# One joined table with sample-split gathers for the last tile, regrouped pair blocks on two queues, and a new order of steps

**Trace summary.** How to read it: one execution, slowest core, us unless ns; L and a number is a source line. 1 busy time by engine, 2 the same in 40 slices (tenths; PEclk the granted TensorE clock), 3 DMA queues, 4 the chain that set the end, 5 groups by cost and what they waited for, 6 DMA issues and landing times.

```text
span 123.4 us, 2759 instructions
## 1 busy us (share of the span) xinstructions
PE 110.9 (90%) x1147; PEld 77.1 (62%) x1152; DVE 54.6 (44%) x136; ACT 45.0 (36%) x93; POOL 72.6 (59%) x76
## 2 busy tenths in 40 slices
PE   6999999999978999988996999599549998898983
PEld 1234345545434455448994999499549997862981
DVE  1599958995949094004673030444300147010011
ACT  4799705042334051427662232145202327011021
POOL 0788788887778877777787878787877400000000
PEclk9999999999999999999999999999976999955899
DMA  3993499371626211212144512122432100200000
GB/s 82 347 373 135 135 419 368 104 230 47 215 57 198 61 45 52 62 43 64 48 89 113 119 44 69 43 61 50 96 82 56 50 5 0 39 26 17 0 0 1
DMA packets 7040, 12.48 MB, mean 101 GB/s; under 512 B 2086, under 2 KB 4458, under 8 KB 6900
## 3 DMA queue, kind: packets, MB, share of 16 engines
q1 hardware_dynamic: 4580, 7.49, 19.2%
q0 software_dynamic: 2304, 4.72, 13.9%
q10 hardware_dynamic: 144, 0.10, 0.4%
HBM read 11.42 MB, written 0.00 MB: 92 GB/s over the span
## 4 chain that ended last, share of the span: by engine, by line
PE 76%; DMA 7%; DVE 5%; SPq 5%; issue 3%; ACT 2%; ACTq 0%; DVEq 0%
PE hot_ps L352 34%; PE h_ps L430 13%; PE gram_ps L392 9%; DMA pair<-gram_sb 5%; SPq L257 5%; PE hot_ps L460 5%; PE turn_ps L368 4%; PE gram_ps L405 4%; PE hot_ps L478 2%; DVE gram_sb L271 2%; DMA h_sb<-ids_pick 2%; DVE one_hot L604 2%; PE h_ps L420 1%; PE gram_ps L490 1%; PE hot_ps L495 1%
## 5 line engine op out<-in xcount | busy, mean ns | idle before, releaser
L330 POOL DMA_INDIRECT rows<-tbl,ids_sb x72 | 72.3, 1005 | 24.5 <-issue 21.6
L352 PE MATMUL hot_ps<-one_hot,rest 128*128 128x512 bf16 x126 | 28.8, 379 | 0.2
L352 PEld LDWEIGHTS hot_ps<-one_hot,rest 128*128 128x128 bf16 x128 | 12.6, 98 | 15.4 <-issue 0.5
L430 PE MATMUL h_ps<-pair,w1p 110*128 110x128 f32 (+3 forms) x128 | 17.2, 298 | 4.0 <-DMA pair<-gram_sb 4.0
L430 PEld LDWEIGHTS h_ps<-pair,w1p 110*128 110x128 f32 (+3 forms) x128 | 16.9, 215 | 4.8 <-issue 4.7
L604 DVE TENSOR_SCALAR one_hot<-hot_ids_f 128x512 bf16<-128x512 f16 x64 | 14.8, 302 | 9.4 <-PE hot_ps L352 8.0
L534 ACT COPY vec<-hot_ps 128x512 f32<-128x512 f32 x8 | 8.5, 1062 | 28.6 <-PE hot_ps L352 28.6
L271 DVE COPY gram_sb<-gram_ps 26x208 f32<-26x208 f32 (+1 forms) x32 | 11.7, 364 | 15.9 <-PE gram_ps L392 14.2
L392 PE MATMUL gram_ps<-vec 128*64 128x52 f32 (+1 forms) x512 | 16.5, 225 | 1.3 <-issue 1.3
L392 PEld LDWEIGHTS gram_ps<-vec 128*64 128x64 f32 x512 | 15.8, 138 | 2.3 <-issue 1.7
L352 PE MATMUL hot_ps<-one_hot,table 128*128 128x512 bf16 x62 | 16.3, 410 | 0.1
(11 more groups left out here) (35 smaller groups left out, 52.5 us busy)
## 6 DMA issues: line engine op xcount, KB each, us to landing
table<-tbl SPq DMA_DIRECT2D x8, 512.0 KB, 3.8
rows<-tbl,ids_sb POOLq DMA_INDIRECT x72, 2.8
w1p<-w_pairs SPq DMA_DIRECT2D x1, 1024.0 KB, 6.4
w1d<-w_dense SPq DMA_DIRECT2D x1, 512.0 KB, 7.6
w_sb<-w SPq DMA_DIRECT2D x1, 512.0 KB
dense_sb<-dense_t SPq DMA_DIRECT2D x1, 256.0 KB, 6.8
pair<-gram_sb SPq DMA_DIRECT2D x4, 55.0 KB
pair<-gram_sb SPq DMA_DIRECT2D x4, 52.0 KB
```

The lines of the kernel that those rows point to most:

```text
L330: pool.indirect_dma_start(rows[:, t % ROWS_RING, n, :], None, tables[n], bass.IndirectOffsetOnAxis(ids_sb[:, t, n:n + 1].bitcast(U32), 0), ...
L352: mm = pe.matmul(hot_ps[:, i % 2, :], high[:, c, :], one_hot[:, i % 2, c, :], start=(n == 0 and c == 0), stop=(n == 2 and c == HOT_CHUNKS ...
L430: return pe.matmul(h1_tile(m), w1p[0:used, c, m * P:(m + 1) * P], pair[0:used, t % 2, c, :], start=False, stop=(c == CHUNKS - 1), skip_gro ...
```

**Timings so far.**

- median of 3 runs: 126.59 us (125.6 to 126.72)
- profiled execution: 125.26 us, span 123.4 us
- PE busy: 110.9 us, 90%
- POOL busy: 72.6 us, 59%, 72 gathers
- DVE busy: 54.6 us, 44%
- ACT busy: 45.0 us, 36%
- PE on the chain that ended last: 76%
- mean granted clock of PE: 0.959

**Task.**

```python
e = jnp.stack([tbl_0[ids[:, 0]], ..., tbl_25[ids[:, 25]]], axis=1)       # 512 x 26 x 128
sd = jnp.einsum('bfd,bd->bf', e, dense)
ss = jnp.einsum('bfd,bgd->bfg', e, e)
iu, ju = jnp.triu_indices(26, k=1)
z = jnp.concatenate([dense, sd, ss[:, iu, ju]], axis=1)
h = jnp.concatenate([z, dense], axis=1)                                  # 512 x 607
h = jnp.maximum(h @ W_top1 + b_top1, 0.0)                                # 512 x 512
h = jnp.maximum(h @ W_top2 + b_top2, 0.0)                                # 512 x 256
y = h @ W_top3                                                           # 512 x 1
```

**Modification.**

- The 18 gathered tables are one table `row_table`. For tiles 0 to 2 an element offset selects the table. For tile 3 the ids have the table's first row added (one addition on DVE), so that one gather takes rows of several tables for fewer samples: nine gathers of two tables by 64 samples, one more such for the second half, then four gathers of four tables by 32 samples, and four more for the last 32 samples. The number of gathers stays 72.
- A unit of products is now 32 samples in a row, and the products of tile 3 are done in stretches of 2, 1 and 1 units. `late_gram` is gone.
- The pair blocks are 16x8, 16x8, 10x10 and 10x10. For tiles 2 and 3 two of the four transfers are issued from ACT's queue.
- Layer one goes block by block, each as soon as its transfer is in.
- ORDER puts other work of PE between the products of a tile and its layer one. There are ten filler matmuls ahead of the last layer one, before it four.
- The spreads of ids contract 128 rows (119 of them zero) instead of 9, two of them ahead of the first hot table and four within it. ACT's five padding copies are spread over the hot stage, and its four clears of late slots are gone.
- The two remainders of a hot table are computed in halves. ReLU outputs are signalled one by one.

```diff
+TABLE_ROWS = {table: rows for rows, named in (
+    (12500, [0, 5, 8, 11, 18, 19, 21, 23]), (125000, [1]), (1250, [2, 4, 9, 10, 12, 16, 20, 22, 25])) for table in named}
+FIRST_ROW = [sum(TABLE_ROWS[t] for t in GATHERED[:n]) for n in range(N_GATHERED)]
...
-BLOCKS = [(0, 0, 5, EARLY), (1, 5, 12, EARLY), (2, 12, EARLY, EARLY), (3, 0, SIDE, SIDE)]
+
+
+BLOCKS = [(0, 0, 16, 18, SIDE), (1, 0, 16, 10, 18), (2, 0, 10, 0, 10), (3, 16, SIDE, 16, SIDE)]
 CHUNKS = len(BLOCKS)
...
+JOBS = [(t * P, P) for t in range(TILES)]
+LAST_JOB = len(JOBS) - 1
+SP_BLOCKS = [BLOCKS] * 2 + [[BLOCKS[0], BLOCKS[2]]] * 2
+ACT_BLOCKS = [[]] * 2 + [[BLOCKS[1], BLOCKS[3]]] * 2
...
-FIRST_WARM_UP, LAST_WARM_UP = 4, 4
-FIRST_SPREADS = 6
-
-RESULTS = [(0, TILES - 1), (TILES - 1, TILES)]
-
-
-SET_SIZES = [4, 4, 4, 2, 2, 2]
-SET_OF = [(sum(SET_SIZES[:q]), sum(SET_SIZES[:q + 1])) for q in range(len(SET_SIZES))]
-assert SET_OF[-1][1] == N_GATHERED and sum(SET_SIZES[-2:]) == LATE
-SETS = len(SET_OF)
-
+FIRST_WARM_UP = 5
+FIRST_SPREADS = 2
+
+RESULTS = [(0, 3), (3, 4)]
+
+
+
+
+def whole_tile(t):
+    return [(n, 1, t * P, P) for n in range(N_GATHERED)]
+
+
+LAST_TILE = (
+    [(n, 2, (TILES - 1) * P, HALF) for n in range(0, N_GATHERED, 2)]
+    + [(0, 2, (TILES - 1) * P + HALF, HALF)]
+    + [(n, 4, BATCH - 2 * UNIT, UNIT) for n in range(2, N_GATHERED, 4)]
+    + [(n, 4, BATCH - UNIT, UNIT) for n in range(2, N_GATHERED, 4)]
+)
+GATHERS = [whole_tile(t) for t in range(TILES - 1)] + [LAST_TILE]
+assert all(len(tile) == N_GATHERED and all(k * b == P for _, k, _, b in tile) for tile in GATHERS)
+
+
+TURN_SIZES = [[4, 4, 4, 4, 2]] * (TILES - 1) + [[4, 4, 1, 1, 4, 2, 2]]
+TURNS = [(t, sum(sizes[:q]), sum(sizes[:q + 1])) for t, sizes in enumerate(TURN_SIZES) for q in range(len(sizes))]
+HOT_TURNS = 10
+
+
...
 ORDER = [
-    ("hot", 0), ("spread", 6), ("spread", 7), ("hot", 1), ("turn", 0, 0), ("hot", 2), ("turn", 0, 1), ("hot", 3),
-    ("turn", 0, 2), ("turn", 0, 3), ("hot", 4), ("turn", 0, 4), ("turn", 0, 5), ("turn", 1, 0), ("hot", 5),
-    ("turn", 1, 1), ("hot", 6), ("turn", 1, 2), ("turn", 1, 3), ("hot", 7), ("turn", 1, 4), ("turn", 1, 5),
-    ("gram", 0), ("gram", 1), ("dense", 0), ("turn", 2, 0), ("turn", 2, 1), ("mlp1", 0), ("turn", 2, 2),
-    ("mlp2", 0), ("dense", 1), ("mlp1", 1), ("turn", 2, 3), ("turn", 2, 4), ("turn", 2, 5), ("gram", 2),
-    ("mlp2", 1), ("dense", 2), ("turn", 3, 0), ("turn", 3, 1), ("mlp1", 2), ("turn", 3, 2), ("mlp2", 2),
-    ("turn", 3, 3), ("dense", 3), ("gram", 3), ("turn", 3, 4), ("turn", 3, 5), ("early_pairs",), ("late_gram",),
-    ("mlp3", 0), ("warm",), ("mlp1", 3), ("mlp2", 3), ("mlp3", 1),
+    ("hot", 0), ("spread", 6), ("spread", 7), ("hot", 1), ("pad", 27), ("turn", 0), ("hot", 2), ("pad", 28), ("turn", 1),
+    ("hot", 3), ("pad", 29), ("turn", 2), ("hot", 4), ("pad", 30), ("turn", 3), ("hot", 5), ("pad", 31), ("turn", 4),
+    ("hot", 6), ("turn", 5), ("hot", 7), ("turn", 6), ("turn", 7), ("gram", 0, 0, 4), ("turn", 8), ("turn", 9),
+    ("dense", 0), ("gram", 1, 0, 4), ("mlp1", 0), ("turn", 10), ("dense", 1), ("mlp2", 0), ("turn", 11),
+    ("mlp1", 1), ("turn", 12), ("turn", 13), ("mlp2", 1), ("turn", 14), ("gram", 2, 0, 4), ("pairs", 2),
+    ("turn", 15), ("turn", 16), ("turn", 17), ("dense", 2), ("gram", 3, 0, 2), ("mlp1", 2), ("turn", 18), ("turn", 19),
+    ("mlp2", 2), ("gram", 3, 2, 3), ("turn", 20), ("turn", 21), ("dense", 3), ("gram", 3, 3, 4), ("pairs", 3),
+    ("mlp3", 0), ("warm", 10), ("mlp1", 3), ("mlp2", 3), ("mlp3", 1),
 ]
...
+        def pair_rows(j, c):
+            return pair[0:block_rows(BLOCKS[c]), j % 2, c, :]
+
+        def move_pairs(engine, j, blocks):
+
+            engine.wait_ge(act_pairs, UNITS * (j + 1))
+            engine.wait_ge(dve_pairs, UNITS * (j + 1))
+            if j >= 2:
+
+                engine.wait_ge(h1_high_done, j - 1)
             for block in blocks:
-                c, first, end, _ = block
-                right_first, right_end = block_rights(block)
-                engine.dma_start(pair[0:block_rows(block), t % 2, c, :],
-                                 gram_sb[first:end, t % 2, right_first:right_end, :]).then_inc(pairs_in[t][block], 16)
+                c, left, left_end, right, right_end = block
+                engine.dma_start(pair_rows(j, c), gram_sb[left:left_end, j % 2, right:right_end, :]
+                                 ).then_inc(pairs_in[j][block], 16)
...
-            for t in range(TILES - 1):
-                move_pairs(sp, t, BLOCKS, UNITS * (t + 1))
-            move_pairs(sp, TILES - 1, SP_EARLY_BLOCKS, UNITS * TILES)
-            move_pairs(sp, TILES - 1, [LATE_BLOCK], UNITS * TILES + 1)
+            for j in range(len(JOBS)):
+                move_pairs(sp, j, SP_BLOCKS[j])
...
             pool.wait_ge(ids_in, 16)
-            for t in range(TILES):
-                for q, (first, end) in enumerate(SET_OF):
-                    if t >= ROWS_RING:
-
-                        pool.wait_ge(turn_done, (t - ROWS_RING) * SETS + q + 1)
-                    for n in range(first, end):
+            for at, (t, first, end) in enumerate(TURNS):
+                if t >= ROWS_RING:
+
+                    pool.wait_ge(turn_done, sum(turn[0] <= t - ROWS_RING for turn in TURNS))
+                for n in range(first, end):
+                    if t < TILES - 1:
                         pool.indirect_dma_start(
-                            rows[:, t % ROWS_RING, n, :], None, tables[n],
+                            rows[:, t % ROWS_RING, n, :], None, row_table,
                             bass.IndirectOffsetOnAxis(ids_sb[:, t, n:n + 1].bitcast(U32), 0),
-                        ).then_inc(rows_in[t][q], 16)
+                            element_offset=FIRST_ROW[GATHERS[t][n][0]] * D,
+                        ).then_inc(rows_in[at], 16)
+                    else:
+                        if n == 0:
+                            pool.wait_ge(last_ids_set, 1)
+                        pool.indirect_dma_start(
+                            rows[:, t % ROWS_RING, n, :], None, row_table,
+                            bass.IndirectOffsetOnAxis(last_ids[:, n:n + 1].bitcast(U32), 0),
+                        ).then_inc(rows_in[at], 16)
...
-                            pe.wait_ge(ready[n], i + 1)
+                        elif c % HALF_CHUNKS == 0:
+                            pe.wait_ge(ready[n], HALVES * i + c // HALF_CHUNKS + 1)
                         mm = pe.matmul(hot_ps[:, i % 2, :], high[:, c, :], one_hot[:, i % 2, c, :],
                                        start=(n == 0 and c == 0), stop=(n == 2 and c == HOT_CHUNKS - 1))
+                    if i == 0 and n == 0:
+                        for spread_next in range(FIRST_SPREADS, 6):
+                            spread(spread_next)
...
+            def gram(t, first, end):
+
+                turned(pe, turns_before(t * P + end * UNIT))
                 if t == 0:
                     pe.wait_ge(hot_out, N_HOT)
                     pe.wait_ge(dense_set, 1)
-                    pe.wait_ge(pad_set, 1)
-                side = EARLY if t == TILES - 1 else SIDE
-                for u in range(UNITS):
+                    pe.wait_ge(pad_set, QUAD - SLOTS)
+                for u in range(first, end):
...
-            def late_gram():
-
-                turned(pe, TILES * SETS)
-                grams_read(TILES * UNITS - 1)
-                for g in range(P // 4):
-                    for half in range(2):
-                        at = gram_first(TILES - 1, 0, half) + 2 * g
-                        mm = pe.matmul(gram_ps[2 * QUAD * half:2 * QUAD * (half + 1), gram_slot(TILES, 0),
-                                               g * 2 * LATE:(g + 1) * 2 * LATE],
-                                       vec[:, at:at + 2, :].rearrange("d b s -> d (b s)"),
-                                       vec[:, at:at + 2, 1 + EARLY:SLOTS], start=True, stop=True)
-                mm.then_inc(gram_done, 1)
...
-                alone = CHUNKS - 1 if t == TILES - 1 else 0
-                for c in range(alone):
-                    pairs_moved(pe, t, c)
+                for c in range(CHUNKS):
+                    pairs_moved(pe, j, c)
                     for m in range(H1_TILES):
-                        add(m, c)
-                for c in range(alone, CHUNKS):
-                    pairs_moved(pe, t, c)
-                for m in range(H1_TILES):
-                    for c in range(alone, CHUNKS):
                         mm = add(m, c)
-                    if m == 1:
-                        mm.then_inc(h1_low_done, 1)
+                        if m == 1 and c == CHUNKS - 1:
+                            mm.then_inc(h1_low_done, 1)
...
+            def keep_warm(n):
+                warm_up(n, turn_ps[:, 0, :])
...
+            act.wait_ge(spread_cleared, 2)
+            for first, end in ((0, FIRST_SPREADS), (FIRST_SPREADS, N_HOT)):
```

(140 more changed lines are left out.)

198 lines of the change are left out of this document (95 added, 103 removed).

**Outcome.** Change in run time: -7.3%.

The changed kernel took 115.72 us, the median of four runs (115.39 to 116.37). The kernel before, run beside it and in the first measurement, took 126.09 us (four runs, 124.17 to 126.72). The ratio is 0.927, with a 95% interval of 0.916 to 0.939. The median is 1.1 us under the low end of the predicted range (116.8). Like for like, 126.59 us times the ratio is 117.4 us, which is inside the range and near its low end.

What follows compares the result with a forecast made beforehand. PE, waiting on the gather stream, bounds the end: last gather lands 99.2, products end 101.4, transfers 106.6, end 116.0, fillers make the span 117.2. Adding 3.2 gives 120.4, taken as 119.9 us; range 116.8 to 123.4.

Steps and rivals of the forecast that it cites:

- The reason given: Tile 3's products: the 4.60 us late stretch goes, and only a quarter of a tile is left behind the last four gathers.
- the 0.5 us that it took off at the end: Whole kernel: 120.4 us lowered to 119.9, since the early stretches should leave PE no backlog.
- the gather stream keeps its times (last start 96.4): POOL's 72 gathers: times unchanged, the last starting at 96.4 and landing 2.8 us later, at 99.2.
- from the landed gather to the end of the products, 101.4: Behind the last gather, 99.2: turns, copies and dense product 1.2 us, a quarter of the products 1.0, ending at 101.4.
- PE waits for the last gather and has no backlog: Kernel's end: PE waits on the gather stream, last landing at 99.2, and early stretches leave it no backlog.
- from the products to layer one, 5.2 us and 1.2 for fillers: Behind tile 3's products: eviction 0.8, two issues per queue 0.8 each, transfer 2.8, reaching 106.6; fillers 1.2 on average.
- The allowance for fillers at 0.50: Ahead of the last layer one: ten fillers instead of four can outlast the transfer at 1.2 GHz; 1.2 us on average.
- from layer one to the end, 9.4 us: Last layer one to span end: 9.0 us as before (114.4 to 123.4) plus 0.4 for four more matmuls, reaching 116.0.
- from the span to the median, 3.2 us: Whole kernel: the median of the runs lies 3.2 us over the profiled span, taking 117.2 to 120.4.
- The strongest way to slower: Gather stream: 0.12 us more per joined-table gather, 72 of them, adds 8.6 us, to 128.5; chance of slower 0.03.

**Why the prediction was right, and where it missed.**

The change was forecast as faster, 119.9 us, and it is: 115.72 us against 126.09. The reason given, that the last tile's products are made once and mostly ahead of the last gathers, holds. The size was too small: the median is 4.2 us under the forecast, and 2.5 if 117.4 us, the old median times the ratio, is put in its place. And PE did not stand waiting for the last gather, as the forecast had it, but for the ninth of the last tile's 18.

**The main cause.** Before, the last tile's products were made in two stretches, 4.04 us for 22 slots and 4.60 us more for the last four, and eviction and transfers of the late pairs followed. With the products made once in the kernel before (one stretch of full width, 4.16 us, behind the last gather, the pair blocks regrouped to fit) it took 118.95 us against 124.41 on the same chip, ratio 0.950. The whole change has 0.927. So removing the second stretch, with the low clock that went with it, is more than half of the gain: 5.0% of 7.3% by the ratios, and 5.5 of 9.1 us by medians on one chip, where the changed kernel was run with its early parts undone.

**The rest** is mostly two parts that both bear on the last gathers. With the remainders of the hot tables put back in one piece the changed kernel took 116.93 us, 1.2 us more. With the last tile gathered table by table it took 117.63 us, 1.9 us more, some of it from a later gather stream.

**The early parts gave nothing.** Wide spreads, padding copies apart, and other work between products and their layer one bring tile 2's products from 80.3 to 77.2 us; but PE then waits 4.4 us for gathers, until 87.0. With all of that undone the kernel took 115.33 us. The prediction had this right in kind: it built the end up from the gathers and gave the early stretches no term but the 0.5 us that it took off at the end.

**Step: the gather stream keeps its times (last start 96.4).** Missed by 1.75 us: it started at 94.64. A gather takes 0.94 us by itself. One that starts under a DVE instruction with two inputs in SBUF ended 0.82 us after the end of that instruction. Before, these instructions took 1.2 us and gathers up to 1.76; with them halved to 0.68 us, at most 1.42. With the halves joined again a gather of 1.96 us appeared, and the last started at 96.77. Part of the 1.75 us is luck: two other traces with the same work on POOL and DVE up to there had the last gather at 95.50 and 95.70. Over five traces with halves and three without, the shift is 1.4 us (means of 95.3 and 96.8).

By the Trainium skill, page "SBUF — State Buffer", section "SBUF: two separate sides", a DVE instruction with two SBUF inputs and a GpSimd one that reads SBUF exclude each other, and the later one waits for the whole instruction. These traces agree: the gather's end follows the end of the one DVE instruction by 0.82 us, whether that takes 1.2 or 0.68 us.

**Step: from the landed gather to the end of the products, 101.4.** Measured 101.30, but the agreement is luck: two misses cancel. The stream was 1.75 us early, and PE was late: the last gather had landed at some 97.1 (94.64 and about 2.5), and PE came to its rows at 98.7. The forecast that PE waits for the last gather and has no backlog was wrong. What it waits for is the gather that starts at 83.39 and lands at 86.94. Two units of products, a layer one, a second layer and a third unit all lie behind the wait that ends at 87, and some of it ran at a clock of 0.50 just behind that wait (eight matmuls in 1.71 us where they take 0.89).

**Step: from the products to layer one, 5.2 us and 1.2 for fillers.** This is the largest miss, 2.75 us: measured 3.65. The sum took 0.8 us of eviction, two issues of 0.8 and a transfer of 2.8, and so let layer one wait for the second transfer of each queue. But it goes block by block: the first transfers were issued at 102.17 and landed 2.7 us later, at 104.9, when the fillers were done as well; the other two landed under the first blocks. The allowance for fillers at 0.50 took the clock of the kernel before into a place where its reason was gone: the clock stayed at 1.00, and ten fillers took 2.27 us.

**Step: from layer one to the end, 9.4 us.** Measured 8.65 (104.95 to 113.6). The sum took 9.0 us of before and 0.4 for four more matmuls, as the chain of before counts 28 and there are 32 now. But there were 32 before as well; the first of them overlap the end of the fillers and are not counted on the chain. From the timeline of the kernel before:

```profile
114.18 4.17 PE L430 MATMUL h_ps<-pair,w1p 110*128 110x128 f32 x32
```

So the 0.4 came from a misread chain. The part on the chain is 3.79 us now and was 3.53. The second layer now starts 0.11 us behind layer one instead of 0.80, as the two halves of the ReLU are signalled one by one.

**Step: from the span to the median, 3.2 us.** In each profiled run the time is 1.8 or 1.9 us over that run's span. The 3.2 was the difference between the median and the span of another, faster run, so 1.3 us of run-to-run spread went in as if it were fixed. Now the median is 2.1 us over the profiled span, 1.1 less than was allowed.

Together: 0.1 + 2.75 + 0.75 + 1.1, less the 0.5 that had been taken off at the end, is 4.2 us, and that is the miss.

**The strongest way to slower** was a longer gather from the joined table. It did not come: the median is 0.95 us for one table and for four.

**What stays open.** How much of the gain is the clock. The mean clock went from 0.959 to 0.985. At two levels of 1.2 and 2.4 GHz this is 10.1 us at the low one before (2 x 0.041 x 123.4) and 3.4 us after, so some 3.4 us less of lost work, an estimate for these two profiled runs. The run that removed the second stretch removed the low clock behind it with it. When the stretch was added to the changed kernel, what followed it took 5.1 us at the low clock, and 3.7 us behind a wide stretch, where the clock stayed up; but its runs spread from 117.6 to 123.5 us, too widely to price the clock over runs. Open too is the share of the second queue and of the regrouped blocks, which were not changed by themselves.

**What to carry to other kernels.**

When an engine finishes early work sooner, look for the next thing that it waits for and is not changed: here every gain before 87 us ended in one wait for gathers. A trick that starts the last tile early on part of its inputs pays only if the parts together cost no more than the whole; splitting by samples left 4.6 us of products (2.41, 1.07 and 1.07, the first partly at the low clock), splitting by tables had made it 8.6. And a gain can sit on a neighbour: shorter DVE instructions moved POOL's stream.

**What the runs showed of the hardware.**

- A gather that started while DVE worked with two inputs in SBUF ended 0.82 us after that instruction: 22.75 and 21.93 us, 28.33 and 27.52 before, 16.84 and 16.02 after the change, 17.38 and 16.56 with the halves joined. A DVE instruction that started during the gather did not lengthen it.
- A stretch of narrow matmuls (8 columns) keeps PE busy by the profile. It was still followed by a clock of 0.55 in the profiled run where it was added to the changed kernel, and of 0.50 in the kernel before; one of the four runs with it added had a mean clock of 1.00. In the profiled run with 21 matmuls of 512 columns in the same place no fall followed.
- Behind PE's waits of 3.2 and 1.1 us for gathers at 82 to 87 us the clock of the changed kernel fell to 0.50. The Trainium skill, page "TensorE: Matmul & The Clock Gate", section "HAM oscillation — how this bites in real kernels", describes falls behind waits for DMA. This trace agrees.
- Where most of these waits was filled with a second layer, the profiled run had a clock of 1.00 throughout and a span of 112.0 us, 1.6 less than the changed kernel, though it started tile 2's products later; of that kernel's four runs two had 0.985 and took 1.4 to 2.4 us longer than the other two.
- The clock is not the same from run to run of one kernel: with the narrow stretch the span went from 115.8 us at 1.00 to 121.7 us at 0.958.
- In the kernel before, the first eight matmuls of 512 columns took 3.48 us, 0.43 each, while the profile shows a granted clock of 1.00; in the changed kernel, behind spreads over 128 rows and one more filler, they took 1.90 us. It had no effect on the end: the kernel with all early parts undone, where they took 3.60 us, was as fast as the changed one.
